# Three last products with keys between attention's first scores, and the first batch's rows split among its first steps

## The edit

The main loop of stage 1 on TensorE ends four groups early (`LATE = 4`): the queries of groups 30 and 31 are made ahead of `with_keys(28)`, and `with_keys` of 29, 30 and 31 follow the scores of steps 0, 1 and 2. Their stacks are made ahead of that, those of groups 30 and 31 in the room of the transposed tokens, which are then no longer read. The evacuations of 29 to 31 stand in steps 0 to 2 of ScalarE and VectorE, behind the exponentials and behind the maxima. The store of group 31 is issued by ScalarE. `first_rows` moves from the groups 26 and 28 of ScalarE's stage 1 into its steps 1 and 2, `first_rows_lo` into GpSimd's steps 2 and 3. SP no longer waits for all stores ahead of stage 2: the first move waits for the stores of slot 0, the second for all. To that end the staging slots are laid out anew and the low and high key weights are put in halves (not shown).

```diff
-    SLOTS, QPS = 4, 3
+    SLOTS, QPS, LATE = 4, 3, 4
...
+        def stack_of(g):
+            return {GP - 2: xT_hi[:, :, 0:CT], GP - 1: xT_lo[:, :, 0:CT]}.get(g, (stack0, stack1)[g % 2][:, :, :])
...
@@ SP, body
+                    if begins:
+                        sp.wait_ge(qk_stored[0], GP // SLOTS * 32)
                     move(n * PPB, 0, begins)
                     if not ends:
                         sp.wait_ge(nat_done, n * 2 + 2)
                         load_raw(n + 1)
                         sp.wait_ge(q_done, n * 2 + 3)
                         load_ct_b(n + 1, 0, stage[:, 0, :])
+                    if begins:
+                        for done in qk_stored:
+                            sp.wait_ge(done, GP // SLOTS * 32)
                     move(n * PPB + 1, 1, begins)
...
-            for g in range(GP):
+            for g in range(GP - 1):
                 store_queries(g)
...
-            for done in qk_stored:
-                sp.wait_ge(done, GP // SLOTS * 32)
             passes(sp, body)
@@ POOL
-            for h in range(2):
-                first_rows_lo(h)
...
                         low(r * SPP + (j - LAG), j % 4)
+                    if begins and u in (2, 3):
+                        first_rows_lo(u - 2)
                     prepare(n, u, par, ends)
@@ ACT
-                if g >= 2:
+                if 2 <= g < GP - 2:
                     act.wait_ge(qk_ready, 2 * (g - 1))
...
-            for g in range(GP):
+            for g in range(GP - 2):
                 c, j = divmod(g, HP)
                 stack_high(g)
+                if g == GP - 3:
+                    stack_high(GP - 2)
+                    stack_high(GP - 1)
                 if g > 0:
                     evacuate_act(g - 1)
...
-                if c == NC - 1 and j in (2, 4):
-                    first_rows((j - 2) // 2)
-            evacuate_act(GP - 1)
...
                     step(r, j, first)
+                    if first and j < LATE - 1:
+                        evacuate_act(GP - LATE + 1 + j)
+                    if first and j == LATE - 2:
+                        act.wait_ge(evac_act, 2 * GP)
+                        act.wait_ge(evac_dve, 2 * GP)
+                        store_pair(act, GP - 1)
+                    if first and j in (1, 2):
+                        first_rows(j - 1)
@@ DVE
-            for g in range(GP):
+            for g in range(GP - 2):
                 c, j = divmod(g, HP)
                 stack_low(g)
+                if g == GP - 3:
+                    stack_low(GP - 2)
+                    stack_low(GP - 1)
...
-            evacuate_dve(GP - 1)
...
                 drain(r, j, first)
+                if first and j < LATE - 1:
+                    evacuate_dve(GP - LATE + 1 + j)
                 dve.wait_ge(exp_done, s + 1)
@@ PE
-            for g in range(GP):
+            for g in range(GP - LATE):
...
-                if g + 2 < GP:
-                    queries(g + 2)
+                queries(g + 2)
                 with_keys(g)
+            queries(GP - 2); queries(GP - 1); with_keys(GP - LATE)
...
+                    if first and j == 0 and c == 1:
+                        pe.wait_ge(stack_lo, 2 * GP)
...
                     step_scores(r, j, first)
+                    if first and j < LATE - 1:
+                        with_keys(GP - LATE + 1 + j)
```

More of the change, by code:

```diff
@@ L212, in whole_layer @@
         wks = put("wks", [P, NH, DC])
+        stack1 = put("stack1", [P, 2, CT], F32R)
         assert put.at <= stage_at
@@ L219, in whole_layer, with of_heads @@
         wq_hi, wq_lo = put("wq_hi", [P, KB, INNER], F32R), put("wq_lo", [P, KB, INNER], F32R)
-        wks_hi, wks_lo = put("wks_hi", [P, NH, DC], F32R), put("wks_lo", [P, NH, DC], F32R)
-        stack1 = put("stack1", [P, 2, CT], F32R)
+        early_hi, late_hi, late_lo, early_lo = (put(f"wks_{n}", [P, NH // 2, DC], F32R) for n in ("hi0", "hi1", "lo1", "lo0"))
+        wks_hi, wks_lo = (early_hi, late_hi), (early_lo, late_lo)
         assert put.at <= landed_at
         put = placer(nc, landed_at, "p1_")
-        staged = [(put(f"out_a{i}", [P, CB, 2, NQ]), put(f"out_b{i}", [DCB, CB, 2, NQ])) for i in range(SLOTS)]
         stack0 = put("stack0", [P, 2, CT], F32R)
+        staged = [(put("out_a0", [P, CB, 2, NQ]), put("out_b0", [DCB, CB, 2, NQ]))]
         x_ident = put("x_ident", [P, P])
         x_stats, x_mv, x_std = put("x_stats", [P, TT, 6]), put("x_mv", [P, TT, 2]), put("x_std", [P, 4, TT])
+        staged += [(put(f"out_a{i}", [P, CB, 2, NQ]), put(f"out_b{i}", [DCB, CB, 2, NQ])) for i in range(1, SLOTS)]
         assert put.at <= part_at
-        stack = (stack0, stack1)
+        def stack_of(g):
+            return {GP - 2: xT_hi[:, :, 0:CT], GP - 1: xT_lo[:, :, 0:CT]}.get(g, (stack0, stack1)[g % 2][:, :, :])
+        def of_heads(parts, h):
+            return parts[h // (NH // 2)][:, h % (NH // 2), :]
         xt = resid
@@ L359, in pt_of, with store_pair @@
             return (last_hi, last_lo) if p in (STEPS - 4, STEPS - 2) else (pt_hi, pt_lo)
+        def store_pair(eng, g):
+            c, j = divmod(g, HP)
+            for buf, rows in zip(staged[g % SLOTS], (slice(0, P), slice(P, DC))):
+                dst = qk_dram[c * CB:(c + 1) * CB, rows, j * 2 * NQ:(j + 1) * 2 * NQ].rearrange("b c n -> c b n")
+                eng.dma_start(dst, buf[:, :, :, :].rearrange("p b h q -> p b (h q)")).then_inc(qk_stored[g % SLOTS], 16)
         def load_pair(eng, n):
@@ L398, in store_queries @@
             def store_queries(g):
-                c, j = divmod(g, HP)
                 sp.wait_ge(evac_act, 2 * g + 2)
                 sp.wait_ge(evac_dve, 2 * g + 2)
-                for buf, rows in zip(staged[g % SLOTS], (slice(0, P), slice(P, DC))):
-                    dst = qk_dram[c * CB:(c + 1) * CB, rows, j * 2 * NQ:(j + 1) * 2 * NQ].rearrange("b c n -> c b n")
-                    sp.dma_start(dst, buf[:, :, :, :].rearrange("p b h q -> p b (h q)")).then_inc(qk_stored[g % SLOTS], 16)
+                store_pair(sp, g)
             def load_raw(n):
@@ L588, in key_weights_lo @@
                 pool.wait_ge(wk_hi_done, i + 1)
-                nc.gpsimd.tensor_tensor(wks_lo[:, heads, :], wks[:, heads, :], bits(wks_hi[:, heads, :]), ALU.subtract).then_inc(wk_lo_done, 1)
+                half, part = i // (WKP // 2), slice(i % (WKP // 2) * NH // WKP, (i % (WKP // 2) + 1) * NH // WKP)
+                nc.gpsimd.tensor_tensor(wks_lo[half][:, part, :], wks[:, heads, :], bits(wks_hi[half][:, part, :]), ALU.subtract).then_inc(wk_lo_done, 1)
             def x_normalised(c):
@@ L766, in key_weights @@
                 act.wait_ge(wk_in[i], 32)
-                nc.scalar.activation(wks_hi[:, heads, :], wks[:, heads, :], ACT.Copy).then_inc(wk_hi_done, 1)
+                half, part = i // (WKP // 2), slice(i % (WKP // 2) * NH // WKP, (i % (WKP // 2) + 1) * NH // WKP)
+                nc.scalar.activation(wks_hi[half][:, part, :], wks[:, heads, :], ACT.Copy).then_inc(wk_hi_done, 1)
             def x_roots(c):
@@ L782, in stack_high @@
                 act.wait_ge(q_ready, g + 1)
-                if g >= 2:
+                if 2 <= g < GP - 2:
                     act.wait_ge(qk_ready, 2 * (g - 1))
-                q, to = qp[g % QPS], stack[g % 2]
+                q, to = qp[g % QPS], stack_of(g)
                 nc.scalar.activation(to[0:DH, 0, :], q[0:DH, :], ACT.Copy, scale=SCALE).then_inc(stack_hi, 1)
@@ L858, in high @@
                     act.wait_ge(second_done, 2)
+                    for done in qk_stored:
+                        act.wait_ge(done, GP // SLOTS * 32)
                 for t0, t1 in THALF:
@@ L1471, in with_keys @@
                 for r in range(2):
-                    h, q = 2 * j + r, stack[g % 2][:, r, :]
+                    h, q = 2 * j + r, stack_of(g)[:, r, :]
                     pe.wait_ge(stack_lo, 2 * g + r + 1)
@@ L1477, in with_keys @@
                     for n, w in enumerate((wks_hi, wks_lo)):
-                        nc.tensor.matmul(ap[r][:, :], w[:, h, 0:P], q, start=n == 0, stop=n == 1)
+                        nc.tensor.matmul(ap[r][:, :], of_heads(w, h)[:, 0:P], q, start=n == 0, stop=n == 1)
                     for n, w in enumerate((wks_hi, wks_lo)):
-                        last = nc.tensor.matmul(bp[r][:, :], w[:, h, P:DC], q, start=n == 0, stop=n == 1)
+                        last = nc.tensor.matmul(bp[r][:, :], of_heads(w, h)[:, P:DC], q, start=n == 0, stop=n == 1)
                     last.then_inc(qk_ready, 1)
             x_turned(0); x_turned(1); queries(0); queries(1)
-            for g in range(GP):
+            for g in range(GP - LATE):
                 c, j = divmod(g, HP)
```

## The computation

```python
q = layernorm(x) @ w_q
k, v = split(ctx @ w_kv)
scores = einsum('bhqd,bhkd->bhqk', q, k) * 64 ** -0.5
attn = softmax(scores)
out = einsum('bhqk,bhkd->bhqd', attn, v)
x = x + out @ w_out + b_out
x = x + time_mix(layernorm(x))
x = x + relu(layernorm(x) @ w1 + b1) @ w2 + b2
```

## The kernel as it stood

| what | value |
|---|---|
| time, median of 3 (lowest, highest) | 2353.97 us (2352.03, 2357.43) |
| the profiled execution: time, span | 2352.82 us, 2351.0 us |
| granted clock of TensorE, mean | 0.997 |
| PE busy (matmul) | 2291.5 us, 97% |
| DVE, ACT, POOL busy | 1812.6, 1542.7, 1646.7 us |
| first and last matmul of the three last `with_keys` | 127.01 to 134.58 us |
| first scores of step 0 | 134.42 us |

### One profiled run, no edit

The page is one execution under the profiler, slowest core; times in us unless marked ns, Lnnn a source line. Parts: engine busy times, 40 slices in busy tenths (PEclk is TensorE's granted clock), DMA queues, the critical chain, the costliest instruction groups (busy, mean ns, idle before and its releaser), DMA issues.

```text
span 2351.0 us, 43942 instructions
## 1 busy us (share of the span) xinstructions
PE 2291.5 (97%) x13696; PEld 2097.1 (89%) x13696; DVE 1812.6 (77%) x3664; ACT 1542.7 (66%) x2696; POOL 1646.7 (70%) x858
## 2 busy tenths in 40 slices
PE   7979999999999999999999999999999999899999
PEld 5769999999999999999999999999999998878788
DVE  7867777777777777777777777777777777679884
ACT  6756666666666666666666666666666666565444
POOL 4238878888888888888888888888888886421111
PEclk9999999999999999999999999999999999999999
DMA  8988888888888888888888888888888886987000
GB/s 228 267 199 189 196 196 197 199 199 200 198 200 199 199 199 199 199 201 199 199 199 199 199 200 199 200 199 200 199 199 199 199 199 162 212 197 198 8 10 28
DMA packets 410273, 438.97 MB, mean 187 GB/s; under 512 B 82528, under 2 KB 380896, under 8 KB 410208
## 3 DMA queue, kind: packets, MB, share of 16 engines
q1 hardware_dynamic: 394384, 427.23, 77.3%
q10 hardware_dynamic: 15824, 10.91, 2.0%
HBM read 167.42 MB, written 52.43 MB: 94 GB/s over the span
## 4 chain that ended last, share of the span: by engine, by line
POOL 44%; issue 25%; PE 18%; SPq 5%; DVE 4%; DMA 2%; ACT 2%; POOLq 0%; ACTq 0%; DVEq 0%
POOL p_pt_lo L640 24%; POOL p_nat L667 7%; POOL p_q_lo L652 5%; POOL p_ct_lo L648 4%; POOL p_ct_hi L659 4%; SPq L441 3%; PE p_scores L1508 3%; PE p_scores L1678 2%; PE p_cols L1665 2%; PE p_scores L1632 2%; PE p_acc L1528 2%; PE p_cols L1574 2%; PE p_scores L1461 1%; DMA p_raw<-o_scratch 1%; PE p_scores L1590 1%
## 5 line engine op out<-in xcount | busy, mean ns | idle before, releaser
L640 POOL TENSOR_TENSOR p_pt_lo<-p_landed,p_pt_hi 128x768 fp32r<-128x768 f32 x504 | 991.1, 1987 | 322.7 <-ACT p_pt_hi L861 322.7
L1528 PE MATMUL p_acc<-p_nat,p_pt_hi 128*128 128x384 f32 x3024 | 887.6, 360 | 7.5 <-POOL p_pt_lo L640 5.7
L1530 PE MATMUL p_acc<-p_nat,p_pt_lo 128*128 128x192 f32 x3024 | 758.2, 251 | 0.0
L897 ACT ACTIVATE p_prob<-p_scores,p_negmax 128x800 f32<-128x800 f32 (+1 forms) x512 | 471.5, 926 | 392.8 <-DVE p_negmax L1222 392.7
L1508 PE MATMUL p_scores<-p_ct_hi,p_q_hi 128*128 128x512 f32 (+2 forms) x2048 | 703.6, 347 | 11.5 <-ACT p_prob L897 11.5
L1508 PE MATMUL p_scores<-p_ct_hi,p_q_lo 128*128 128x512 f32 (+2 forms) x2048 | 703.1, 347 | 0.0
L1528 PEld LDWEIGHTS p_acc<-p_nat,p_pt_hi 128*128 128x128 f32 x3024 | 567.4, 188 | 17.1 <-POOL p_pt_lo L640 10.1
L1530 PEld LDWEIGHTS p_acc<-p_nat,p_pt_lo 128*128 128x128 f32 x3024 | 577.0, 191 | 0.0
L861 ACT ACTIVATE p_pt_hi<-p_landed 128x768 fp32r<-128x768 f32 x504 | 398.6, 838 | 166.0 <-PE p_acc L1532 123.8
L1230 DVE STREAM_TRANSPOSE turned<-p_prob 128x1536 f32<-128x1536 f32 x256 | 452.5, 1768 | 0.0
L1508 PEld LDWEIGHTS p_scores<-p_ct_hi,p_q_hi 128*128 128x128 f32 x2048 | 389.0, 190 | 56.8 <-ACT p_prob L897 12.7
(11 more groups left out here) (229 smaller groups left out, 3126.2 us busy)
## 6 DMA issues: line engine op xcount, KB each, us to landing
p_landed<-turned SPq DMA_DIRECT2D x2032, 104.0 KB, 2.3
resid<-in_ctx SPq DMA_DIRECT2D x128, 288.0 KB, 5.0
o_scratch<-resid SPq DMA_DIRECT2D x256, 96.0 KB, 2.7
qk_scratch<-p_out_a SPq DMA_DIRECT2D x32, 512.0 KB, 5.1
p_stage<-qk_scratch SPq DMA_DIRECT2D x31, 512.0 KB, 3.8
p_stage<-qk_scratch SPq DMA_DIRECT2D x62, 256.0 KB, 4.2
p_stage<-in_ctxT SPq DMA_DIRECT2D x31, 401.0 KB, 4.7
p_stage<-in_ctxT SPq DMA_DIRECT2D x62, 200.5 KB, 5.6
```

Of the source, the lines that this page charges most:

```text
L640: nc.gpsimd.tensor_tensor(pt_lo[:, t0:t1, :, :], by_tile(slot, t0, t1), bits(pt_hi[:, t0:t1, :, :]), ALU.subtract).then_inc(pt_lo_done, 1)
L897: nc.scalar.activation(prob[:, lo:hi], scores[:, S0 + lo:S0 + hi], ACT.Exp, bias=negmax[:, par:par + 1], accum_out=rowsum[:, par, h:h + 1] ...
L1528: nc.tensor.matmul(acc[k % 2][:, 0:2 * DC], pt_hi[:, t, :, :].rearrange("p i x -> p (i x)"), x[:, t, :], start=t == 0, stop=False, skip_gr ...
L1530: nc.tensor.matmul(acc[k % 2][:, 0:DC], pt_lo[:, t, :, :].rearrange("p i x -> p (i x)"), x[:, t, 0:DC], start=False, stop=False, skip_grou ...
```

## Timing with the edit

New time over old: 0.9988, so close to no change.

| | before | after |
|---|---|---|
| time, median of 22 runs each (lowest, highest) | 2355.70 us (2352.03, 2358.01) | 2352.03 us (2347.80, 2357.37) |
| ratio of after to before, 95% interval | | 0.9988 [0.9983, 0.9994] |
| profiled execution: time, span | 2352.82, 2351.0 us | 2351.68, 2349.9 us |
| PE busy | 2291.5 us | 2291.7 us |
| first scores of step 0 | 134.42 us | 124.47 us |

The kernel is faster by 0.12%, 2.8 us by the ratio (1.4 to 4.0), where 8.3 us were forecast; its median, 2352.03 us, lies above the 2342.5 to 2350.5 that the forecast allowed. The two medians alone differ by 3.7 us, which lies within the same interval.

The account below looks back on a forecast made before the run. Stage 1's end was taken as paced by TensorE and evacuations, steps 0 to 3 by their 6.49 us round, later steps by full TensorE. Gains of 7.0 + 0.5 + 0.8, near 8.3 us, gave 2345.7 us, range 2342.5 to 2350.5.

Parts of the forecast that it names:

- the forecast summed 7.5: Start of the steps: 7.0 us from earlier scores plus 0.5 us from the row split leaving stage 1.
- 0.8 was to be gained: At step 4, around the first move: 0.8 us in the sum for a shorter wait for data, put at up to 1.
- step 0 starts 7.4 us earlier, less some tenths: End of stage 1: scores start near 127 us instead of 134.4, less some tenths waiting for group 31's stack.
- 0.5 for the row split taken out of stage 1: Stage 1: taking out the 1.31 us row split may give half a microsecond more.
- the moved products, evacuations and splits fit the idle times of steps 0 to 2: Early steps: 1.9 us products fit 2.3 us gaps, 1.4 us VectorE evacuations fit 2.00; ScalarE's 3.6 fits 3.6 to 4.6.
- the steps keep 6.49 us: Steps 0 to 3: the 6.49 us cadence should hold, as the moved work fits the engines' idle times.
- TensorE is full from step 4 on: From step 4: TensorE is busy 19.95 us of 20, so the gain at the start should reach the end.
- the wait for the first move's data would shrink by up to 1 us: Step 4: group 0's move waited 2.25 us beside batch 1's context load; that load coming later may return up to 1 us.
- The way to the other side: Step 5: late load stalls ScalarE; in sequence with second move, 8 to 9 us lost, about 2356 us; no separate chance.

## Afterwards

### Why the prediction was right in its direction and wrong in its size

The change was forecast to save 8.3 us and saved 2.8 (1.4 to 4.0). The main cause of the gap is the first move of weights from VectorE's transposes to the layout of the product: with the change it lands 18.1 us after its two steps are transposed, against 13.2 before, so TensorE idles 5.37 us ahead of the first product against 0.75, and of the 9.50 us that the steps had gained only 3.23 are left at the maximum of step 5. With the loads that stood ahead of the move issued earlier, and the last group's store kept away from it, 8.47 of 9.79 us were left, and the kernel took 7.8 us (5.0 to 10.6) less than the one before. With the store kept away alone it took 7.3 us (4.7 to 9.7) less, with the loads issued earlier alone 5.7 (3.3 to 8.0): the store's part shows in the time too, clear of the change's own 2.8, and the loads' part only in the traces. (The two kernels with the last store put away leave out that group's own queries and store another group's in their place, the same amount.)

Two errors partly cancelled. The steps had 9.50 us of lead at step 3 where the forecast summed 7.5, and around the first move 6.27 were lost where 0.8 was to be gained. With 7.5 and the same loss, only 1.2 us would have been left, an estimate from these two; so that the time came out clear of no change is in part luck.

Point by point:

- **That step 0 starts 7.4 us earlier, less some tenths, plus 0.5 for the row split taken out of stage 1.** Right in mechanism, too small: the scores start 9.95 us earlier, at 124.47 against 134.42 us. The split of the first batch's rows, moved alone, brought 2.51 us and not 0.5; the other 7.44 are the 7.4 forecast. The term was sized from the 1.31 us of one split on ScalarE. In the kernel before, TensorE idled 2.69 us ahead of a product with keys at 118.78 us and then ran at half speed until 122.1; with the split moved that product began at 117.99 at full speed. Delay and half speed together make some 2.4 us, an estimate from these rows; no run parts them.
- **That the moved products, evacuations and splits fit the idle times of steps 0 to 2, so that the steps keep 6.49 us.** Right: the maxima of steps 0 to 3 lie 6.49 to 6.50 us apart after, too (129.82, 136.31, 142.81, 149.30).
- **That TensorE is full from step 4 on, so what the start gains reaches the end.** This is the step that failed. The full engine was read from a window at 180 us; between it and step 3 stands the first product, which waits for a move through DMA. In the kernel before that move was ready just in time, with 0.75 us of idle time on TensorE, and its 11.43 us of issuing are no shorter when the steps begin earlier. Pulled forward by 9.5 us, it met SP, which issues the DMAs in the order of its program, still busy: the store of group 30, the last but one, waits for an evacuation that now stands in step 1, and the three loads of the next batch's queries, which before fell into SP's idle time, come behind that store. So the move began 3.31 us after it was ready. With these loads issued earlier it began 0.1 us after (but then took 14.81 us of issuing and not 13.09, and the first product came 1.64 us earlier).
- **That the wait for the first move's data would shrink by up to 1 us, since a load of context that ran beside it comes later.** Wrong in sign, and in its reason. SP issued that load only at 161.50 us in the kernel before, behind all 16 pieces of the move, so it took little from it. What runs beside the move after the change is the store of the last group, 768 KB issued by ScalarE at 145.91 us. Without it the move's issues took 11.03 us instead of 13.09. The wait grew from 2.25 to 7.12 us. The Trainium skill, page DMA: Bandwidth & Descriptors, section Issuing engines are not separate DMA queues, says that DMAs begun by ScalarE, SyncE or GpSimd all run on the same 16 engines and interleave. This case agrees: SP's issues took 13.09 us with ScalarE's store beside them and 11.03 without.
- **What had no term at all: the clock.** Behind the 5.37 us of idle time the first 3.8 us of the product ran at a granted clock of 0.50, which is 1.2 GHz, and product and next scores took 10.33 us where they had taken 8.96. This is the last 1.37 us of the six. With the loads issued earlier and the last store put away, TensorE idled 1.82 us and the same stretch took 8.97. With the loads issued earlier alone it idled 3.99 us, began at full speed, fell to half for 3.1 us within the product, and took 10.18. The Trainium skill, page TensorE: Matmul & The Clock Gate, section Part 1: The HAM clock gate, has the engine fall to 1.2 GHz when idle and return to 2.4 GHz when busy. The traces agree on the two levels: 512-column matmuls followed each other by 0.43 us at 0.50 and by 0.23 us at 1.00. On idleness they agree in part, since in that last kernel the clock fell while matmuls already ran, 0.97 us after the idle time had ended.
- **The way to the other side, a late load of batch 1's rows that stalls ScalarE in step 5.** It did not happen. The load was to come some 10 us later; it was issued from 156.93 us where it had been 161.50, so it came 4.6 us earlier and, counted against the steps, 4.9 later, and ScalarE began the split of those rows at 169.28 without a wait. A DMA did arrive late and stall ScalarE, as feared, but it was the first move, a step earlier.

The two terms of the first move make 4.97 us (3.31 of late start and 1.66 of a longer issue) where 4.91 were lost up to the first product, and the clock cost 1.37; 4.91 and 1.37 are, to 0.01 us, the 6.27 by which the lead fell from 9.50 to 3.23. That the late start and the longer issue delay the product is shown by the runs; how much each costs by itself is less sharp, since the two are not independent: issued at once, the move took 14.81 us, and 12.73 with the last store away as well. The store of group 30, which then stands straight ahead of it and was still landing for some 4 us, is the likely reason; no run tests it. What is not settled is a drift of about 1 to 3 us that the traces of all five changed kernels show against the one trace of before between steps 12 and 39; the execution of before that was traced is 2.9 us under its median, and nothing tells the kernel's part from the execution's.

### What to carry to other kernels

A gain at the start of a pipelined phase is worth what the slowest way into its first full step lets through, so before such a gain is booked to the end, the chain from the earlier start to the first use has to be walked for every engine and queue on it, the queue that issues the DMAs too. A window in which an engine is full says nothing of the step before it. When work is pulled ahead, look at what each in-order program has in front of the next critical item: something that cost nothing in a pause, here three loads and a store, becomes the wait once the pause is gone, and a transfer that is put on another engine's queue can still take its time from the one beside it (13.09 us of issuing against 11.03 here).

### What was unexpected

- Issuing one move, 16 pieces of 104 KB, took SP between 11.03 and 14.81 us for the first move of the six kernels traced, and 10.3 us for the second move in each. The issue of a piece is not a fixed cost: it grew when another store ran. The move's last piece had landed about 1.7 us after its issue ended (156.89 to 158.59 us after, 161.46 to 163.17 before). So here the crowding showed in the length of the queue's own line, and not behind it.
- With the three loads moved out of its way, the move gave back half of what it gained: issued 3.38 us earlier, it took 1.72 us longer (14.81 against 13.09), with the last group's store beside it in both.
